# A recurrent scan on one core: the new gate's state products first, then reset, then update

## The edit

The state products of each step run in the order new, reset, update instead of reset, new, update. The wait for the refilled `ps_hn` moves with the new gate's products to the head of the state part. `STATE_ORDER` also sets the order in which the state weights are loaded and split, and which gate's products wait for the state's parts.

```diff
-STATE_ORDER = (GATE_R, GATE_N, GATE_Z)
+STATE_ORDER = (GATE_N, GATE_R, GATE_Z)
...
             def state_step(t, r_bank, z_bank, z_seeded=None, count=0, first_step=False):
-                state_products(GATE_R, r_bank, t, first_step).then_inc(r_sum_ready, 1)
                 if not first_step:
                     pe.wait_ge(seed_hn_ready, t)
                 state_products(GATE_N, ps_hn, t, first_step).then_inc(hn_sum_ready, 1)
+                state_products(GATE_R, r_bank, t, first_step).then_inc(r_sum_ready, 1)
                 if z_seeded is not None:
                     pe.wait_ge(z_seeded, count)
                 state_products(GATE_Z, z_bank, t, first_step).then_inc(z_sum_ready, 1)
```

## The computation

```python
def cell(h, x):
    gi = x @ W_ih + b_ih
    gh = h @ W_hh + b_hh
    i_r, i_z, i_n = jnp.split(gi, 3, axis=-1)
    h_r, h_z, h_n = jnp.split(gh, 3, axis=-1)
    r = jax.nn.sigmoid(i_r + h_r)
    z = jax.nn.sigmoid(i_z + h_z)
    n = jnp.tanh(i_n + r * h_n)
    h_new = (1.0 - z) * n + z * h
    return (h_new, h_new)
...
x = x + scan(cell, cond, x)
```

## Where the time went without the edit

| what | value |
|---|---|
| median of 3 runs | 1050.5 us (1050.42 to 1051.37) |
| profiled execution, its own time | 1048.67 us |
| its span | 1046.9 us |
| TensorE busy | 1023.7 us, 98% |
| VectorE busy | 680.2 us, 65% |
| ScalarE busy | 543.0 us, 52% |
| GpSimd busy | 321.9 us, 31% |
| twelve state matmuls of one gate, in the chain | 2.80 us |
| share of TensorE in the chain that ended last | 92% |
| granted clock of TensorE, mean | 0.996 |

### Profiler output for the unedited kernel

One profiled execution on the slowest core, in us unless ns is written; L12 is line 12 of the kernel. 1 busy time (PEld: TensorE's weight loads), 2 busy tenths in 40 slices (PEclk: granted clock), 3 DMA queues, 4 the chain that ended last, 5 costly groups with the idle time before them and its releaser, 6 DMA issues.

```text
span 1046.9 us, 13765 instructions
## 1 busy us (share of the span) xinstructions
PE 1023.7 (98%) x4359; PEld 818.5 (78%) x4359; DVE 680.2 (65%) x1421; ACT 543.0 (52%) x1234; POOL 321.9 (31%) x498
## 2 busy tenths in 40 slices
PE   9887999999999999999999999999999999999997
PEld 6675788888888888888888888888888888888885
DVE  6778666666566566666666666666566566566575
ACT  7454555455455455455455555455555455555452
POOL 2745332322332322322322322322322322322320
PEclk9998999999999999999999999999999999999999
DMA  9230110110110110110110110110110110110110
GB/s 328 74 132 30 31 41 21 41 41 20 40 40 20 40 40 20 40 40 20 40 40 20 40 40 20 40 40 20 40 40 20 40 33 27 40 36 24 40 31 21
DMA packets 24938, 45.87 MB, mean 44 GB/s; under 512 B 2508, under 2 KB 2764, under 8 KB 24920
## 3 DMA queue, kind: packets, MB, share of 16 engines
q1 hardware_dynamic: 24776, 45.39, 13.0%
q10 hardware_dynamic: 144, 0.26, 0.1%
HBM read 28.86 MB, written 16.78 MB: 44 GB/s over the span
## 4 chain that ended last, share of the span: by engine, by line
PE 92%; DVE 5%; ACT 1%; DMA 1%; issue 0%; POOL 0%; DVEq 0%; SPq 0%; ACTq 0%
PE ps_r L314 37%; PE ps_z L314 24%; PE ps_hn L314 16%; PE ps_in L314 8%; PE ps_g L314 6%; DVE hT L859 1%; DVE w_lo L847 1%; DMA x_raw<-x_t 1%; DVE scratch L902 0%; ACT hT L501 0%; DVE h L904 0%; DVE hT_blocks L851 0%; DVE scratch L887 0%; DVE scratch L885 0%; DVE scratch L899 0%
## 5 line engine op out<-in xcount | busy, mean ns | idle before, releaser
L709 POOL TENSOR_TENSOR l_lo<-sums,l_hi 128x256 fp32r<-128x256 f32 (+1 forms) x90 | 92.2, 1024 | 362.3 <-ACT l_hi L501 362.3
L501 ACT ACTIVATE hT<-hT_blocks 32x128 f32<-32x128 f32 x441 | 136.0, 308 | 66.5 <-DVE hT_blocks L851 62.1
L885 DVE TENSOR_TENSOR scratch<-scratch,ps_hn 128x512 f32<-128x512 f32 x64 | 44.0, 687 | 158.9 <-PE ps_hn L314 158.9
L859 DVE COPY hT<-hT_blocks 32x128 f32<-32x128 f32 x567 | 134.3, 237 | 8.9
L574 ACT ACTIVATE scratch<-scratch 128x512 f32<-128x512 f32 x64 | 40.5, 633 | 182.8 <-DVE scratch L887 182.8
L314 PE MATMUL ps_r<-w_hi,l_hi 128*128 128x512 f32 x316 | 125.0, 396 | 2.0 <-DVE w_lo L847 1.7
L314 PE MATMUL ps_r<-w_lo,l_hi 128*128 128x512 f32 x316 | 124.8, 396 | 0.4 <-DVE w_lo L847 0.4
L314 PE MATMUL ps_r<-w_hi,l_lo 128*128 128x512 f32 x316 | 124.7, 396 | 0.0
L314 PE MATMUL ps_r<-wh_hi,hT_hi 128*128 128x512 f32 x256 | 102.4, 400 | 11.6 <-DVE hT_lo L865 11.6
L314 PE MATMUL ps_r<-wh_lo,hT_hi 128*128 128x512 f32 x256 | 101.9, 398 | 0.0
L314 PE MATMUL ps_r<-wh_hi,hT_lo 128*128 128x512 f32 x256 | 101.7, 397 | 0.0
(11 more groups left out here) (110 smaller groups left out, 2182.9 us busy)
## 6 DMA issues: line engine op xcount, KB each, us to landing
x_raw<-x_t SPq DMA_DIRECT2D x63, 256.0 KB, 2.7
out_t<-out_both SPq DMA_DIRECT2D x63, 256.0 KB, 2.1
raw<-w_ih SPq DMA_DIRECT2D x13, 512.0 KB, 6.0
raw<-w_hh SPq DMA_DIRECT2D x4, 512.0 KB, 9.5
raw<-w_ih SPq DMA_DIRECT2D x5, 256.0 KB, 4.7
out_both<-w_hh SPq DMA_DIRECT2D x1, 512.0 KB, 7.9
scratch<-w_hh SPq DMA_DIRECT2D x1, 512.0 KB, 8.8
x_raw<-x_t ACTq DMA_DIRECT2D x1, 256.0 KB, 4.3
```

The lines of the kernel that those rows point to most:

```text
L501: return nc.scalar.activation(to, what, ACT.Copy)
L709: return tt(to, what, hi.bitcast(f32), sub)
L859: last = nc.vector.tensor_copy(to, what)
L885: tt(n_gate, n_gate, ps_hn[:, :], mult).then_inc(r_ghn_ready, 1)
```

## A guess before measuring

The prediction took TensorE to set the pace away from the ends, busy for 98% of the span. Loop 9, start 7, refill and end 1 summed to 17 us more: 1067 us, range 1059 to 1076.

## Timing with the edit

Slower: a run takes 2.0% more time than it did.

The changed kernel took 1070.89 us (median of 4 runs, 1069.21 to 1073.48) against 1050.46 us before. The ratio is 1.0195, 95% interval 1.0173 to 1.0218: about 20 us slower.

A forecast was written before the change was run, and what follows sets the result against it.

The forecast's parts named there:

- The loop: After odd steps, the refill of ps_hn ends late and TensorE waits about 0.3 us; over 29 windows, 9 us.
- No gap before the odd steps of the loop: After even steps the window is three matmuls longer and L934 is not there, so no gap was expected.
- That the gap needs both the late Sigmoid and the late refill: Loop, theory for the follow-ups: gap needs the Sigmoid 2.8 us late and the refill ending last; 11.5 us over 28 pairs.
- The start: Steps 1, 3 and 4: weight rounding and VectorE's low parts slide by up to 2.8 us each; 7 us, part hidden.
- The refill and the end: Beside the loop and the start's rounding, 1 us was put on the refill and the end.

## Afterwards

### Why the prediction was right, and by how much its terms missed

The main cause of the 20 us is that the reset gate's Sigmoid comes 2.8 us (twelve matmuls) later, and that two things stand behind it. One is the loop's state, which with the refill of `ps_hn` wanted at the head of the state part reaches TensorE too late: with the refill alone moved ahead of the block moves (ScalarE's copies for the state's transpose), the new order took 1058.95 us instead of 1070.89, 11.9 us less. The other is the rounding of the weight sums in steps 1, 3 and 4: with the rounding alone moved ahead of the Sigmoid it took 1060.37 us, 10.5 less. With both moved it took 1048.35 us, against 1049.85 us for the kernel before beside it. In the start the late rounding shows in the trace as longer waits of TensorE and, in and behind them, a lower clock: 3.55 us more idle time and 6.5 us more for the same 282 matmuls.

Point by point. The prediction was 1067 us in a range of 1059 to 1076, from 9 us in the loop, 7 in the start and 1 for the refill and the end.

- The loop, a gap of 0.3 us before each even step, 29 times, because the refill ends too late: right in mechanism, small in size. The state came 0.56 us late (0.6 was forecast), the refill ended last, and the next state part slipped by 0.31. What the sum left out is what the gap costs behind it: the first matmul after a wait spaces the next 0.34 us off instead of 0.23, 0.10 us more. Each pair lost 0.41, and steps 5 to 61 lost 11.51 us where 9 were put down.
- No gap before the odd steps of the loop: right. Of the 29 waits for the refill 26 stand before even steps of the loop, the others before steps 1, 4 and 63.
- That the gap needs both the late Sigmoid and the late refill: the old order with the wait at the head took 1051.75 us and lost nothing from step 5 to 61, and the new order with an early refill lost 0.15 us there, although its state was as late.
- The start, 7 us by rounding that slides behind the Sigmoid: the rounding did slide, but the slide was too small in the prediction and the clock was missing from it. By step 5 the trace of the change is 10.5 us behind. That trace is of the slowest of the four executions; by the medians the start and the end together lost 8.9 us (20.4 less the loop's 11.5), where 8 were put down. In step 1 the rounding slid by 5.97 us, not by at most 2.8: the first state product waited for the refill until 41.28 instead of 40.83 (0.45), the twelve matmuls are 2.80, and the other 2.7 are the granted clock of 0.50 under the first fourteen of the 24 matmuls ahead of the Sigmoid. VectorE gave 2.55 us of the slide back, since its five low parts took 3.10 us instead of 5.65.
- The clock, a term that the sum lacked: the half clock in step 1 does not make the start slow by itself. With the rounding moved ahead it was the same 0.50 over the same stretch, and the state part of step 2 began 0.54 us behind the kernel before, not 4.79. Where the rounding does queue, it counts. Between the state parts of steps 1 and 5 TensorE was busy for 75.53 us in the changed kernel, 69.03 in the kernel before and 70.36 with the rounding moved ahead, so 6.5 of the 10.05 us lost there are slower matmuls. That the longer waits brought the lower clock is argued from where its stretches lie, in and right behind the waits; no run changed the clock alone.
- The refill and the end, 1 us: too small. The last two steps and the tail lost 2.8 us in the trace, so in one execution of each kernel. The last wait for the state grew from 1.98 to 2.69 us and was followed by a granted clock of 0.52 from 1057.50 to 1061.00; the kernel before kept 1.00 there.

The terms sum to 17 us, the medians differ by 20.4; of the 3.4 between them the loop makes 2.5. The edit of the rounding gave by step 5 more than the change had lost there, 13.1 against 10.5 us. So a part of what it gives would perhaps be open to the old order too. That was not tried, and so the share of the late rounding in the start's loss is not measured exactly.

### What to carry to other kernels

When matmuls are reordered, follow the gate whose sum slides, and list all that stands behind its first consumer in the in-order queues of ScalarE and VectorE, one-off work of the start included; that list, not the number of matmuls, holds the price. Where such a delay lengthens a wait of TensorE, look at the granted clock behind it too: in the start here the slower matmuls cost more than the waits. When the order moves a bank's first use to the head, look at where the bank's refill stands in its engine's order: here a slack of 0.37 us became a gap in nearly every pair, and moving one instruction closed it. A gap of 0.15 us in the list of waits cost 0.41 us a time here, so count a gap from the distance of the same instruction in the two traces.

### What the runs showed of the hardware

- A short wait costs more than the list of waits shows. With 0.15 us shown, the first matmul starts 0.31 us late, since a record is 0.40 us long and matmuls start 0.23 apart; it is then 0.49 us long, and the second starts 0.34 us behind it instead of 0.23.
- TensorE's clock fell to its lower level of 1.2 GHz behind some waits: granted 0.50 behind a wait of 3.60 us in step 1, where it stayed 1.00 behind 3.04, and 0.52 from 1057.50 to 1061.00 behind 2.69 us at the end, where it stayed 1.00 behind 1.98. These are single executions. In 19 executions of the kernel before the mean granted clock lay between 0.991 and 0.997, so the same kernel has more of the lower level in one execution than in another. The Trainium skill, in "TensorE: Matmul & The Clock Gate", section "What's actually happening", says that a gate sets the clock by how busy the engine has been lately. These stretches agree with it.
- VectorE's subtraction of two operands in SBUF runs at very different speeds. Five low parts took 5.65 us in the kernel before, 3.10 in the changed one and 8.07 with the rounding first. GpSimd was busy beside them for 4.43 us of the 5.65 and for 7.99 us of the 8.07; in the changed kernel it was idle until 67.84, while they ran from 51.78 to 54.88. The DMA engines moved nothing in the first two stretches (share 0.00). GpSimd in the changed kernel:

```profile
48.67 0.46 POOL L725 TENSOR_TENSOR sums<-x_raw 128x128 f32<-128x128 f32 x1
67.84 0.46 POOL L727 TENSOR_TENSOR sums<-x_raw 128x128 f32<-128x128 f32 x1 [18.71 <-DMA x_raw<-x_t]
```

and in the kernel before, where the low parts ran from 45.82 to 51.47:

```profile
46.13 1.63 POOL L767 TENSOR_TENSOR raw<-raw 128x512 f32<-128x512 f32 x1
47.72 1.74 POOL L791 TENSOR_TENSOR bias<-bias 128x512 f32<-128x512 f32 x1
49.42 0.91 POOL L725 TENSOR_TENSOR sums<-x_raw 128x128 f32<-128x128 f32 x1
```

Both sides are slowed: GpSimd's subtraction of line L725 took 0.91 us beside the low parts and 0.46 alone. The Trainium skill, in "GPSIMD Engine Reference", section "1. Specifications", says that GpSimd's interfaces to SBUF are shared with VectorE, with contention for VectorE instructions that have two inputs in SBUF. The three times agree with that.
